# Layer 2's causal attention: two batches at a time, in three units instead of four

**Profile.** How to read it: one execution, slowest core, us unless ns; L and a number is a source line. 1 busy time by engine, 2 the same in 40 slices (tenths; PEclk the granted TensorE clock), 3 DMA queues, 4 the chain that set the end, 5 groups by cost and what they waited for, 6 DMA issues and landing times.

```text
span 330.0 us, 8893 instructions
## 1 busy us (share of the span) xinstructions
PE 298.5 (90%) x2985; PEld 208.0 (63%) x2985; DVE 235.1 (71%) x1484; ACT 244.0 (74%) x501; POOL 189.0 (57%) x236
## 2 busy tenths in 40 slices
PE   3998897799999999979999967999999999799995
PEld 2785455566566666847786554656666668476784
DVE  6585865878787787764286656988988867666265
ACT  6838748798999998965454467999999989654722
POOL 7870038888898989133120097989889880641000
PEclk9999999999999999999999979999999999999999
DMA  6999429999999800000000300000000000000012
GB/s 190 258 225 230 115 79 239 229 232 211 233 226 214 204 2 3 2 0 0 2 0 25 89 17 2 3 1 3 3 2 3 1 2 3 0 2 0 0 47 84
DMA packets 45037, 26.25 MB, mean 80 GB/s; under 512 B 2368, under 2 KB 43840, under 8 KB 44992
## 3 DMA queue, kind: packets, MB, share of 16 engines
q1 hardware_dynamic: 44704, 25.35, 35.6%
q10 hardware_dynamic: 288, 0.33, 0.3%
HBM read 20.95 MB, written 1.05 MB: 67 GB/s over the span
## 4 chain that ended last, share of the span: by engine, by line
PE 45%; POOL 22%; DVE 19%; ACT 6%; issue 5%; DMA 2%; SPq 0%; DVEq 0%; POOLq 0%; ACTq 0%
POOL WORK L386 16%; DVE WORK L1341 8%; PE P L763 8%; PE P L746 8%; PE P L603 6%; PE P L624 6%; PE P L649 3%; PE P L529 2%; DMA WORK<-in_x 2%; PE P L613 2%; DVE ST L1159 2%; PE P L710 1%; PE P L634 1%; DVE WORK L1229 1%; DVE V L1461 1%
## 5 line engine op out<-in xcount | busy, mean ns | idle before, releaser
L386 POOL TENSOR_TENSOR WORK<-WORK,MX 128x1024 f32<-128x1024 f32 x64 | 120.1, 1897 | 48.8 <-DVE MX L1341 48.3
L624 PEld LDWEIGHTS P<-CST,WORK 128*128 128x128 f32 x512 | 57.0, 142 | 25.7 <-issue 22.7
L624 PE MATMUL P<-CST,WORK 128*128 128x128 f32 x512 | 68.6, 277 | 3.9 <-ACT WORK L1018 2.7
L1341 DVE CUSTOM_DVE_ANT_0 WORK<-P,FS 128x128 f32<-128x128 f32 x256 | 56.5, 286 | 18.2 <-PE P L603 18.2
L1018 ACT ACTIVATE WORK<-WORK 128x1024 f32<-128x1024 f32 x64 | 67.5, 1055 | 1.1 <-POOL WORK L386 1.0
L1341 DVE CUSTOM_DVE_ANT_0 WORK<-P,CST 128x128 f32<-128x128 f32 x256 | 56.5, 286 | 14.0 <-PE P L603 14.0
L649 PE MATMUL P<-WORK,VP 128*32 128x128 f32 x1024 | 41.2, 279 | 2.8 <-DVE gcm L1324 2.8
L1341 DVE DVE_READ_ACCUMULATOR2_ANT MX<- 128x1 f32 x512 | 42.6, 83 | 0.0
L603 PE MATMUL P<-KM,QF 32*128 32x512 f32 x256 | 36.5, 640 | 1.6 <-DVE MX L1341 1.5
L1027 ACT ACTIVATE WORK<-P 128x512 f32<-128x512 f32 x64 | 34.7, 594 | 2.5 <-PE P L624 1.7
L1030 ACT ACTIVATE WORK<-P 128x1024 f32<-128x1024 f32 x32 | 32.3, 1008 | 3.2 <-PE P L624 3.2
(11 more groups left out here) (179 smaller groups left out, 541.3 us busy)
## 6 DMA issues: line engine op xcount, KB each, us to landing
FS<-in_fside_Bx16xSxS SPq DMA_DIRECT2D x64, 256.0 KB, 6.4
WORK<-in_x SPq DMA_DIRECT2D x4, 256.0 KB, 3.5
KM<-WORK SPq DMA_DIRECT2D x16, 64.0 KB, 1.9
WF<-in_w_ff SPq DMA_DIRECT2D x2, 512.0 KB, 7.1
KM<-FS SPq DMA_DIRECT2D x16, 64.0 KB, 1.9
out<-WORK SPq DMA_DIRECT2D x3, 256.0 KB, 2.3
WA<-in_w_attn SPq DMA_DIRECT2D x1, 512.0 KB, 5.9
V<-MSK SPq DMA_DIRECT2D x2, 256.0 KB, 6.7
```

The source lines that it names most:

```text
L386: pool.tensor_tensor(SE[:, c, :, :], SE[:, c, :, :], MX[:, c, :, None].to_broadcast([128, HU, S]), ALU.subtract).then_inc(a_sub, 1)
L624: ins = tr(P[:, 4 + half, S * j:S * j + S], SE[:, v % 4, HQ * half + j, :], ident)
L1341: ins = v.tensor_tensor_reduce(SE[:, c, hh, :], ps[:, j, :], bias, 1.0, -3.0e38, ALU.add, ALU.max, accum_out=MX[:, c, hh:hh + 1])
```

**Starting point.**

| | before |
|---|---|
| median of 3 runs | 333.19 us |
| the profiled execution's own time | 331.82 us |
| its span | 330.0 us |
| granted TensorE clock | 0.993 |
| PE / DVE / ACT / POOL busy | 298.5 / 235.1 / 244.0 / 189.0 us |
| GpSimd's subtraction L386, both layers | 64 times, 1897 ns each |

**Computes.**

```python
# layer 2, x: (16, 128, 128)
Q = (h @ Wq + bq).reshape(B, T, 16, 8).transpose(0, 2, 1, 3)   # K and V alike
scores = jnp.einsum('bhqd,bhkd->bhqk', Q, K) / np.sqrt(8)
scores = jnp.where(jnp.tril(jnp.ones((T, T), dtype=bool)), scores, -jnp.inf)
attn = jax.nn.softmax(scores, axis=-1)
ctx = jnp.einsum('bhqk,bhkd->bhqd', attn, V)
...
# last stage: for each of 32 columns, for U and for V
q = Q[:, i] / (jnp.linalg.norm(Q[:, i]) + EPS)
coeffs = q @ Q[:, i + 1:]
Q = Q.at[:, i + 1:].add(-jnp.outer(q, coeffs))
```

**Modification.** Layer 2's attention gets functions of its own. Partitions 0 to 63 of a unit are queries of batch 2p, partitions 64 to 127 are queries of batch 2p+1. Units 3p and 3p+1 are the upper 64 queries of both batches against all 128 keys, 8 heads each. Unit 3p+2 is the lower 64 queries against the lower 64 keys, all 16 heads, so the block of lower queries and upper keys, which the mask blanks, is never made. That makes 24 units in place of 32. Score matmuls and products with V are now made per batch: they have 64 columns of queries each, and the products with V keep their 8 matmuls per batch and unit. The values for the third unit are copied by DMA to both partition halves (VE). The layout of V in SBUF changes for both layers.

```diff
@@ constants
-    c[:, C_CAUS:C_CAUS + 128] = np.where(np.tril(np.ones((n, n), bool)), 0.0, NEG)
+    causal = np.where(np.tril(np.ones((n, n), bool)), 0.0, NEG)
+    c[:, C_CAUS:C_CAUS + 128] = np.concatenate([causal[HS:], causal[HS:]])
+    c[:, C_EARLY:C_EARLY + HS] = np.concatenate([causal[:HS, :HS], causal[:HS, :HS]])
@@ SyncE
...
+                sp.wait_ge(p_v, NG + g + 1)
+                grp = slice(GB * g, GB * g + GB)
+                for h2 in range(2):
+                    sp.dma_start(VE[64 * h2:64 * h2 + 64, grp, :, :].rearrange("k b h e -> k b (h e)"),
+                                 VP[0:64, grp, HU * h2:HU * h2 + HU, :].rearrange("k b h e -> k b (h e)")).then_inc(ve_landed[g], 16)
@@ GpSimd
+            def shift_pair(p, j):
+
+                c = (3 * p + j) % 4
+                pool.wait_ge(c_add, 8 * p + (2, 4, 8)[j])
+                n = H if j == 2 else HU
+                probs = SE[:, c, :, :].rearrange("p a k -> p (a k)").rearrange("p (h k) -> p h k", h=n)
+                pool.tensor_tensor(probs, probs, MX[:, c, 0:n, None].to_broadcast([128, n, HU * S // n]), ALU.subtract).then_inc(c_sub, 1)
...
-            for b in range(B):
-                slot(1, b)
-                if b == 0:
+            for p in range(NP):
+                shift_pair(p, 0)
+                shift_pair(p, 1)
+                gs_turn(GS + 2 * p)
+                shift_pair(p, 2)
+                gs_turn(GS + 2 * p + 1)
+                if p == 0:
                     x_and_bo(NG - 1)
@@ TensorE
+            def causal_attention():
+
+                def late_scores(p):
+
+                    if p % 2 == 0:
+                        pe.wait_ge(p_qf, NG + p // 2 + 1)
+                        pe.wait_ge(km_landed[p // 2], 2 * HQ * 16)
+                    pe.wait_ge(*((c_add, 8 * p) if p else (a_add, 2 * NU)))
+                    for k in range(4):
+                        rows = slice(32 * k, 32 * k + 32)
+                        for x in range(2):
+                            mm(P[HS * x:HS * x + HS, k, :], QF[rows, 2 * p + x, HS:S], KM[rows, 2 * p + x, :, :].rearrange("p j t -> p (j t)"),
+                               start=True, stop=True, skip_group_check=True).then_inc(c_qk, 1)
+
+                def early_scores(p):
+
+                    pe.wait_ge(c_add, 8 * p + 4)
+                    for k in range(4):
+                        rows = slice(32 * k, 32 * k + 32)
+                        for x in range(2):
+                            mm(P[HS * x:HS * x + HS, k, 0:HQ * HS], QF[rows, 2 * p + x, 0:HS], KM[rows, 2 * p + x, :, 0:HS],
+                               start=True, stop=True, skip_group_check=True).then_inc(c_qk, 1)
+
+                def transposes(v):
+                    if v == 0:
+                        pe.wait_ge(p_v, NG + 3)
+                    else:
+                        pe.wait_ge(c_pT, v)
+                    pe.wait_ge(c_exp, v + 1)
+                    for j in range(HU):
+                        ins = tr(P[:, 4 + j // HQ, S * (j % HQ):S * (j % HQ) + S], SE[:, v % 4, j, :], ident)
+                    ins.then_inc(c_T, 1)
+
+                def pv(v):
+
+                    p, j = v // 3, v % 3
+                    pe.wait_ge(c_pT, v + 1)
+                    if j == 0:
+                        if p:
+                            pe.wait_ge(c_cs, p)
+                        else:
+                            pe.wait_ge(p_v, 2 * NG)
+                    for x in range(2):
+                        b = 2 * p + x
+                        if j == 2:
+                            if v % 6 == 2 and x == 0:
+                                pe.wait_ge(ve_landed[p // 2], 2 * 16)
+                            for i in range(HU):
+                                at = 2 * S * x + S * (i // 4)
+                                ins = mm(P[32 * (i % 4):32 * (i % 4) + 32, 6, at:at + HS], VE[:, b, i, :],
+                                         pT[:, v % 2, i, HS * x:HS * x + HS], start=True, stop=True, skip_group_check=True)
+                        else:
+                            at = 2 * S * x + S * j + HS
+                            for h2 in range(2):
+                                for r in range(4):
+                                    ins = mm(P[32 * r:32 * r + 32, 6, at:at + HS], VP[:, b, HU * h2 + 4 * j + r, :],
+                                             pT[:, v % 2, 2 * r + h2, HS * x:HS * x + HS],
+                                             start=(h2 == 0), stop=(h2 == 1), skip_group_check=True)
+                    ins.then_inc(c_pv, 1)
+
+                def back(b):
+
+                    pe.wait_ge(c_cs, b // 2 + 1)
+                    pe.wait_ge(a_ctx, B + b)
+                    pe.wait_ge(gs_mask, min(2 * GS, GS + b + 4))
+                    for m in range(2):
+                        ins = tr(P[:, 7, S * m:S * m + S], cs[:, b % 2, S * m:S * m + S], ident)
+                    ins.then_inc(a_ct, 1)
+
+                for p in range(NP):
+                    late_scores(p)
+                    if p == 0:
+                        gs_dots(GS)
+                        values(1, 1)
+                        values(1, 2)
+                        early_scores(0)
+                        transposes(0)
+                        values(1, 3)
+                        gs_dots(GS + 1)
+                        continue
+                    transposes(3 * p - 2)
+                    if p >= 2:
+                        back(2 * p - 4)
+                    pv(3 * p - 3)
+                    gs_dots(GS + 2 * p)
+                    transposes(3 * p - 1)
+                    pv(3 * p - 2)
+                    early_scores(p)
+                    pv(3 * p - 1)
+                    transposes(3 * p)
+                    if p >= 2:
+                        back(2 * p - 3)
+                    gs_dots(GS + 2 * p + 1)
+
+                pe.wait_ge(c_add, 8 * NP)
+                turn_context(1, 0)
+                turn_context(1, 1)
+                transposes(NV - 2)
+                pv(NV - 3)
+                back(B - 4)
+                out_projection(1, 0)
+                transposes(NV - 1)
+                pv(NV - 2)
+                out_projection(1, 1)
+                back(B - 3)
+                turn_context(1, 2)
+                pv(NV - 1)
+                out_projection(1, 2)
+                back(B - 2)
                 back(B - 1)
@@ ScalarE
+            def causal_attention():
+
+                def exps(v):
+                    act.wait_ge(c_sub, v + 1)
+                    af(SE[:, v % 4, :, :], SE[:, v % 4, :, :], ACT.Exp).then_inc(c_exp, 1)
+
+                def evac(v):
+                    if v >= 2:
+                        act.wait_ge(c_pv, v - 1)
+                    act.wait_ge(c_T, v + 1)
+                    af(pT[:, v % 2, :, :].rearrange("p h k -> p (h k)"), P[:, 4:6, :].rearrange("p a k -> p (a k)"), ACT.Copy).then_inc(c_pT, 1)
+
+                values(1, 1)
+                values(1, 2)
+                exps(0)
+                gs_norm_of(GS)
+                evac(0)
+                values(1, 3)
+                exps(1)
+                for p in range(1, NP):
+                    gs_norm_of(GS + 2 * p - 1)
+                    exps(3 * p - 1)
+                    evac(3 * p - 2)
+                    gs_norm_of(GS + 2 * p)
+                    evac(3 * p - 1)
+                    exps(3 * p)
+                    exps(3 * p + 1)
+                    evac(3 * p)
+
+                out_projection(1, 0)
+                out_projection(1, 1)
+                exps(NV - 1)
+                evac(NV - 2)
+                gs_norm_of(2 * GS - 1)
+                evac(NV - 1)
+                out_projection(1, 2)
+                rstd_of(5, 0)
+                act.preload_act_table_set("gelu_and_others")
+                act.wait_ge(p_mean, 3)
+                normed_here(cS, V, 0)
@@ VectorE
+            def causal_attention():
+
+                def late(p, half):
+
+                    u = 3 * p + half // 2
+                    c = u % 4
+                    if half % 2 == 0 and u >= 4:
+                        dve.wait_ge(c_T, u - 3)
+                    dve.wait_ge(c_qk, 16 * p + 2 * half + 2)
+                    ps = P[:, half, :].rearrange("p (h k) -> p h k", k=S)
+                    for j in range(HQ):
+                        hh = HQ * (half % 2) + j
+                        ins = v.tensor_tensor_reduce(SE[:, c, hh, :], ps[:, j, :], CST[:, C_CAUS:C_CAUS + S], 1.0, -3.0e38, ALU.add, ALU.max,
+                                                     accum_out=MX[:, c, hh:hh + 1])
+                    ins.then_inc(c_add, 1)
+
+                def early(p):
+
+                    u = 3 * p + 2
+                    c = u % 4
+                    if u >= 4:
+                        dve.wait_ge(c_T, u - 3)
+                    for k in range(4):
+                        dve.wait_ge(c_qk, 16 * p + 8 + 2 * k + 2)
+                        for j in range(HQ):
```

(129 more changed lines are left out.)

167 lines of the change are left out of this document (67 added, 100 removed).

**Forecast.** Layer 2's attention loop, about 10.06 us per pair with no engine slack, was taken as the bound; seven periods saving 6 us and the tail 1.9 give 333.2 - 6 - 1.9 = 325.3. Predicted 325.5 us, range 321 to 331.

**Outcome.** Change in run time: -3.5%.

The kernel after the change takes 321.22 us (median of 4 runs, 321.06 to 322.17) against 333.21 us before: a ratio of 0.9646, 95% interval 0.9623 to 0.967. That is faster by 12.0 us, in the forecast direction and at the low edge of the range; the forecast, 325.5 us, was 4.3 us too high.

What follows compares the result with a forecast made beforehand.

Steps and rivals of the forecast that it cites:

- A gain needs every engine relieved: Layer 2's attention loop: no engine has slack (busy 17.44 to 19.20 of 20 us), so all four must lose work.
- Three subtractions instead of four, three exponentials and copies instead of four: Layer 2, per pair: GpSimd saves 1.9 us, leaving some 7.1; ScalarE saves 2.1 us, leaving 7.6.
- TensorE's narrow matmuls: Layer 2, per pair: 96 narrow product records for 64, counted as nothing gained despite eight fewer transposes; scores unchanged.
- The prediction's way to be slower: Narrow matmuls not side by side: score phase 2 us, products 1.2 per unit, pair 10.6, kernel 336; slower 0.06.
- let VectorE stand still: Layer 2's loop: VectorE waits about 1.2 us while the lower scores are made in banks it just freed.
- the forecast period of 9.2 to 9.3 us: Layer 2's loop: time per pair of batches after the change, laid out with new waits, against about 10.06 us before.
- seven periods: Layer 2's loop: seven pair periods each gain 0.8 to 0.9 us, 6 us together.
- a tail with one subtraction less: Tail behind layer 2's loop: one GpSimd subtraction fewer, 1.9 us less.

**Why the prediction was right about the direction, and short by a third.**

**The main cause.** The change takes between an eighth and a fifth of the busy time per pair of batches from all four engines at once (TensorE 9.61 to 7.90 us, VectorE 8.78 to 7.60, ScalarE 9.57 to 7.91, GpSimd 9.11 to 7.31), and that is what shortens the pair from 10.13 to 8.89 us. Before, four limits lay within 0.7 us of each other: the chain through GpSimd's subtractions (10.13 us per pair), ScalarE's work (9.81), the exchange of scores and masks between TensorE and VectorE (9.79) and TensorE's own work (9.50). Each of these numbers but the first is the pace at which the kernel before stopped when its engines were let off part of their work one after the other, mostly by doing six of eight heads: GpSimd relieved, 329.6 us; GpSimd and ScalarE, 328.9; with an eighth of VectorE's masks, 326.8; with TensorE too, 8.76 us per pair and 320.6 us, against the change's 8.89 and 321.2. In that last kernel the busy times per pair are 7.95, 7.88, 8.02 and 7.42 us, close to the change's, and the order of work is the old one. None of the smaller sets that were tried came within 5 us of it; other sets of two or three engines were not tried. ScalarE, the busiest beside TensorE (19.20 of 20 us), gave nothing that could be measured when relieved alone: 331.6 against 332.4 us, ratio 0.9992 (0.9961 to 1.0024).

The Trainium skill's page "Perfetto Trace Analysis", section "Identifying the Most-Contended Engine", calls the engine with the highest occupancy the one to optimize first. Here that engine was ScalarE, and its relief by itself was worth nothing that could be measured; the chain of waits, which named GpSimd's subtractions first, was the better guide.

**"A gain needs every engine relieved": right for most of the gain.** The prediction read this from four busy times between 17.4 and 19.2 of 20 us. GpSimd's relief alone gave 2.8 us, but the last step, TensorE's, gave 6 of the 12.

**"Three subtractions instead of four, three exponentials and copies instead of four": right.** One subtraction kept its 1.90 us and one exponential 1.06 us (1.05 before), and the stage from 240 to 260 us has all engines below 18 us busy. The prediction left GpSimd 7.1 us of work per pair and ScalarE 7.6; they have 7.31 and 7.91.

**The step that was priced wrong: TensorE's narrow matmuls.** The prediction counted the products with V, twice as many and half as wide per unit, as no gain, and the scores as unchanged. Measured in the chain, 32 narrow product records took 0.58 us where 16 wide ones took 0.57, so three units save one whole 0.57; and the scores of a pair took 1.10 + 0.76 us instead of 2 x 1.19. With eight transposes less (0.87 us) these durations add up to about 0.57 - 0.03 + 0.52 + 0.87 = 1.9 us less per pair, and TensorE's busy time fell by 1.7, where the prediction's own terms, the transposes alone, come to 0.9. The prediction's way to be slower, narrow matmuls that don't run side by side, with 2 us for a score phase and 1.2 us for the products of a unit, fell by the same durations. The prediction also let VectorE stand still for about 1.2 us while the lower scores are made; it waits 0.49 us. In the timeline of the changed kernel, the last number of the second line is that wait:

```profile
227.45 0.69 PE L735 MATMUL P<-KM,QF 32*64 32x256 f32 x16
...
228.29 0.23 DVE L1582 CUSTOM_DVE_ANT_0 WORK<-P,CST 128x64 f32<-128x64 f32 x1 [0.49 <-PE P L735]
```

These two terms point the way in which the forecast period of 9.2 to 9.3 us missed the measured 8.89; the gain per pair was 1.24 us, not 0.85. They are TensorE's matmuls and VectorE's wait for some of them. How much each gives was not tested, and the prediction doesn't write out how it laid the pair out in time.

The Trainium skill's page "TensorEngine Tiling (Array Packing)", section "Key Properties", says that different tiles can load weights and multiply in parallel. This trace agrees, before and after: in the feed-forward 8 records on the full array with 512 moving columns each took 3.63 us in the chain, 0.89 ns per column, and at that price the 2048 moving columns of a unit's products would take 1.8 us, by estimate; they took 0.57 us as 16 wide records and 0.58 as 32 narrow ones.

**The sum counted periods and the tail wrongly.** The prediction gave seven periods, 6 us together, and 1.9 us for a tail with one subtraction less. The tail from the last subtraction to the second group's residual took 6.76 us against 6.54, so it gave nothing; but the first two pairs gained 4.3 us between them, of which 2.5 are two ordinary periods. The whole loop gave 11.8 us, which is eight periods of 1.24 us and 1.8 us at its start. Which wait at the start gave those 1.8 us was not tested. The 321.2 us lie 0.2 us inside the forecast range, and that is luck in part: the 2 us too much for the tail, and the 1.3 us that the next point takes back, stood against about 6 us too little for the loop.

**A term that was missing: the clock behind the loop.** At the start of the feed-forward the changed kernel is 1.3 us slower than before over the same work (14.75 against 13.43 us). Its stages from 266 to 274 us:

```profile
core 0: us, PE busy (x) PEld busy (x) DVE busy (x) ACT busy (x) POOL busy (x), PEclk, DMA share, GB/s
...
266.00:270.00 4.00, 1.46 (x11) 0.84 (x9) 2.73 (x14) 3.35 (x7) 0.00 (x0) 1.00 0.00 0
270.00:274.00 4.00, 3.96 (x14) 2.31 (x14) 3.04 (x11) 1.75 (x3) 2.13 (x2) 0.61 0.02 6
```

TensorE was busy 1.46 of 4 us, waiting for VectorE's copy of a whole pair and for the second of its two divisions, and then was granted 0.61 of its clock for four microseconds that are full of matmuls: it sat for most of them at the lower of its two levels, 1.2 GHz. What that cost can be read from the chain, with the same matmuls first before and then after the change:

```profile
283.48 1.12 PE P L746 x2
284.60 0.44 PE P L729 x4
```

```profile
271.63 1.95 PE P L876 x2
273.58 0.85 PE P L859 x4
```

These two groups alone take 1.24 us longer, nearly all of the 1.3. In the kernel before, the same point has 2.00 and 0.49 of 2 us busy in two stages, and the clock stays at 1.00. The reduced-work kernel with all four engines relieved shows the drop too (0.62 and 0.53 in two stages of 2 us), and the same stretch takes it 14.57 us. That the longer idle time is what brought the clock down is argued from these rows, not tested.

**The new order, a plausible explanation, isn't the main one.** In the changed kernel the Gram-Schmidt step stands between subtractions and has left the chain that ended last. With that order alone the kernel before took 333.1 us against 332.4, ratio 0.9987 (0.9953 to 1.0021). In the middle of the loop it did gain 0.3 us per pair, down to 9.84 us, where ScalarE is busy 19.59 of 20 us; its first two pairs lost 3.4 us again, in part of them at a lower granted clock of TensorE (0.72 from 200 to 210 us, before 1.00); why they are longer was not tested. And with the old order and about the change's busy times the kernel before reached the change's time. What the order is worth once the work is less was not tried.

**What to carry to other kernels.**

In a loop like this one, with all engines busy for 87 to 96% of the time, a relief of one of them was worth only the distance to the next limit, 0.32 us of 10.13 for the first. Judge a change by the limit that it relieves least, and expect much of the gain only when the last one is relieved: here TensorE's step brought 6 of the 12 us. A reduction of the work in place (six of eight heads, engine by engine) measures these distances one by one in a few lines of edit. Small matmuls on separate parts of the array should be priced by the time of a group in the chain, not by the count of their records.

**What was unexpected of the hardware.**

- Column-wise small matmuls: 32 records of 128 rows, 32 weight columns and 64 moving columns took 0.58 us in the chain, 18 ns each on average, against 36 ns for those with 128 columns (16 in 0.57 us). The Trainium skill's page "TensorE: Matmul & The Clock Gate", section "Wait — 56ns, not 53.3ns?", says that start-to-start never drops below about 25 ns however small the matmul is; measured here as an average over matmuls on four separate groups of columns, it does.
- A mask of 64 columns on VectorE took 0.14 us from start to start, one of 128 columns 0.21: half the width saved a third.
- GpSimd's subtraction took 1.90 us for 1024 elements per partition and 1.47 for 768, nearly in proportion.
- A relief of ScalarE by 3.2 of 19.2 us in 20 us of a loop changed the time by nothing that could be measured.
